# A graph network with its norm scales and biases folded into the next layer's weights, and three loops put in another order

**Profile.** How to read it: one execution, slowest core, us unless ns; L and a number is a source line. 1 busy time by engine, 2 the same in 40 slices (tenths; PEclk the granted TensorE clock), 3 DMA queues, 4 the chain that set the end, 5 groups by cost and what they waited for, 6 DMA issues and landing times. The chain is left out here.

```text
span 9821.4 us, 81829 instructions
## 1 busy us (share of the span) xinstructions
PE 3690.1 (38%) x19005; PEld 2913.1 (30%) x19005; DVE 5231.7 (53%) x14540; ACT 1628.2 (17%) x2943; POOL 5834.0 (59%) x5515
## 2 busy tenths in 40 slices
PE   7662673940544185441850027500241002420043
PEld 3651452520511175111850026400231002420043
DVE  8665555357597685976754377733864111111133
ACT  1441010311300033000330013300121000100011
POOL 1562677750077675776757710277276776777676
PEclk9876775555666566665565555655555555555555
DMA  1342224213422034220442213422121112221233
GB/s 43 110 111 60 71 80 76 52 28 69 94 49 52 14 70 90 49 52 14 68 90 48 52 25 68 87 52 46 35 52 33 29 39 45 58 43 35 44 74 70
DMA packets 1643399, 558.98 MB, mean 57 GB/s; under 512 B 1534230, under 2 KB 1574758, under 8 KB 1641382
## 3 DMA queue, kind: packets, MB, share of 16 engines
q1 hardware_dynamic: 1467174, 388.22, 18.2%
q0 software_dynamic: 176000, 168.44, 9.1%
HBM read 386.89 MB, written 169.32 MB: 57 GB/s over the span
## 5 line engine op out<-in xcount | busy, mean ns | idle before, releaser
L1812 POOL DMA_INDIRECT hz<-k_h_rows,far_idx x1008 | 1069.1, 1061 | 307.1 <-issue 307.1
L1630 PE MATMUL psw<-ident,hz 128*96 128x128 f32 x2352 | 529.7, 417 | 1271.0 <-DVEq L1427 1270.9
L1384 POOL DMA_INDIRECT bufA<-scanned_rows,end_idx x784 | 754.1, 962 | 275.3 <-issue 248.8
L1643 PEld LDWEIGHTS psm<-wz,xT 96*128 96x128 f32 x4704 | 823.1, 275 | 46.4 <-issue 45.3
L1630 PEld LDWEIGHTS psw<-ident,hz 128*96 128x96 f32 x2352 | 446.4, 198 | 1308.8 <-issue 1287.5
L1643 PE MATMUL psm<-wz,xT 96*128 96x48 f32 x4704 | 827.3, 354 | 16.5 <-ACT xT L1573 16.1
L1802 POOL DMA_INDIRECT bufC<-k_h_rows,first_end x4 | 3.8, 958 | 1253.5 <-POOLq L104 1253.5
L1812 POOL DMA_INDIRECT bufA<-k_h_rows,far_idx x560 | 622.0, 1111 | 170.6 <-issue 170.6
L1930 DVE TENSOR_TENSOR_SCAN G<-same_prev,G 128x56 f32<-128x56 f32 x672 | 149.7, 304 | 960.0 <-ACT G L1909 960.0
L859 POOL DMA_INDIRECT edges_by_src<-G,slot_i x392 | 382.9, 977 | 440.9 <-DVE slot_i L810 322.9
L1573 ACT COPY xT<-psw 96x512 f32<-96x512 f32 (+1 forms) x672 | 323.8, 533 | 1750.4 <-PE psw L1630 1736.1
(11 more groups left out here) (433 smaller groups left out, 12766.3 us busy)
## 6 DMA issues: line engine op xcount, KB each, us to landing
k_h_rows<-bufC SPq DMA_DIRECT2D x224, 336.0 KB
hz<-k_h_rows SPq DMA_DIRECT2D x224, 336.0 KB
bufD<-edges_by_src SPq DMA_DIRECT2D x140, 280.0 KB
hz<-keys_by_tile SPq DMA_DIRECT2D x28, 896.0 KB
scanned_rows<-G SPq DMA_DIRECT2D x14, 1372.0 KB
hz<-k_h_rows,far_idx POOLq DMA_INDIRECT x1008
node_rows<-G SPq DMA_DIRECT2D x28, 574.0 KB
hz<-low_digits_by_tile SPq DMA_DIRECT2D x14, 896.0 KB
```

The lines of the kernel that those rows point to most:

```text
L1384: pool.indirect_dma_start(bufA[:, b, t, 0:HC], None, d_seg[:, :], bass.IndirectOffsetOnAxis(ap=end_idx[:, at:at + 1], axis=0)).then_inc(g[ ...
L1630: last = pe.transpose(psw[0:2 * H, q, (t % 4) * P:(t % 4 + 1) * P], hz[:, b, t, :], ident[:])
L1643: done = pe.matmul(psm[:, 2 * (b % 2) + t // 8, (t % 8) * 64:(t % 8) * 64 + H], xT[:, t * P:(t + 1) * P], wz[:], start=True, stop=True)
L1812: pool.indirect_dma_start(landing[b][:, t, :], None, d_kh[:, :], far).then_inc(g[b], 16)
```

**Timings so far.**

| what | before |
|---|---|
| median of three runs | 9802.86 us (9788.63 to 9807.94) |
| the profiled execution, its span | 9823.1 us, 9821.4 us |
| mean granted clock of TensorE | 0.597 |
| PE, PEld busy | 3690.1 us (38%), 2913.1 us (30%) |
| DVE (VectorE) busy | 5231.7 us (53%) |
| ACT (ScalarE) busy | 1628.2 us (17%) |
| POOL (GpSimd) busy | 5834.0 us (59%) |
| one weights stage: first load issued, end of its last copy on VectorE, first work of the stage behind it | 6109.24, 6123.34, 6126.37 us |

**Task.**

```python
def _ln(x, g, b):
    m = x.mean(-1, keepdims=True)
    v = ((x - m) ** 2).mean(-1, keepdims=True)
    return (x - m) * jax.lax.rsqrt(v + 1e-05) * g + b
...
h = _ln(h + agg / tot[:, None], gn, bn)
logm = jnp.log(jnp.clip(node_mult, 1.0, None))
for i in range(L):                                  # L = 4
    Q = _ln(h @ Wq[i], gq[i], bq[i])
    K = _ln(h @ Wk[i], gk[i], bk[i])
    qi = Q[src]
    kj = K[dst]
    score = (qi * kj).sum(-1) + 0.1 * (edge_attr * qi[:, :RBF]).sum(-1) + logm[dst]
    smax = jax.ops.segment_max(score, src, num_segments=N)
    es = jnp.exp(jnp.minimum(score - smax[src], 20.0))
    denom = jax.ops.segment_sum(es, src, num_segments=N)
    alpha = es / (denom[src] + 1e-10)
    m = h[dst] @ Wm[i]
    aggi = jax.ops.segment_sum(alpha[:, None] * m, src, num_segments=N)
    z = jnp.concatenate([h, aggi], axis=-1) @ Wu[i]
    z = jnp.where(z > 0, z, 0.01 * z)
    h = _ln(h + z, go[i], bo[i])
return h
```

**Patch.** Five things are altered. First, gains and biases of the norms ahead of a layer are multiplied into the weights of that layer. The normed rows are stored without them, a column of ones (and the sum of the softmax weights) carries the biases, and the node stage's product also gives the row itself: z comes as 0.99 z and 0.01 z + h, so that relu of one plus the other is h + leaky(z). Its product has 96 columns instead of 48 and 98 rows instead of 96. Second, all layers' weights are made once, in `take_order`, and stored; each layer loads them. Third, the node stage of a layer uses one set of products instead of two, finishes a chunk ahead of the next variance, and ScalarE squares before its next relu. Fourth, the Q/K stage sums the squares of a chunk ahead. Fifth, the sort issues its loads in another order, and the parts of the second sort's scatters are cut differently.

```diff
@@ sort_edges, sync @@
                     load_lo(1)
-                    load_keys(1)
                     tables_out(sp, s)
                     for n in range(NCH):
                         if n + 2 < NCH:
                             sp.wait_ge(s["r_square"], n + 1)
                             load_lo(n + 2)
-                            sp.wait_ge(s["r_equal"], (n + 1) * CH)
-                            load_keys(n + 2)
-                            sp.wait_ge(sc[n % 2], (n // 2 + 1) * 16 * CH)
-                            load_pay(n + 2)
+                        if n + 1 < NCH:
+                            sp.wait_ge(s["r_equal"], n * CH)
+                            load_keys(n + 1)
+                        if n >= 2:
+                            sp.wait_ge(sc[n % 2], n // 2 * 16 * CH)
+                            load_pay(n)
@@ weights, once, in take_order (15 loads, 16 stores) @@
+        def weights_vector(v, s):
...
+            link(v.tensor_tensor(w_in, flat_qk, bc(gain_of, 2 * H), ALU.mult))
+            link(v.tensor_tensor(w_own[:, :, 0], w_u1, bc(gain_of, H), ALU.mult))
+            link(v.tensor_scalar(w_own[:, :, 1], w_own[:, :, 0], 0.01, None, ALU.mult))
+            link(v.tensor_scalar(w_own[:, :, 0], w_own[:, :, 0], 0.99, None, ALU.mult))
+            for n in range(LAYERS):
+                link(v.scalar_tensor_tensor(w_own[:, n, 1], ident[0:H, 0:H], gain_of[:, n:n + 1], w_own[:, n, 1], ALU.mult, ALU.add))
...
@@ node_step, vector @@
-                            both(lambda q: v.tensor_tensor(hz[:, b, rows[q], H:2 * H], G[:, half(n, q), 0:H],
-                                                           bc(weight[:, half(n, q)], H), ALU.mult))
+                            w = HC if leaky else H
+                            both(lambda q: v.tensor_tensor(hz[:, b, rows[q], H:H + w], G[:, half(n, q), 0:w],
+                                                           bc(weight[:, half(n, q)], w), ALU.mult))
...
-                            both(lambda q: v.tensor_tensor(tmp2[:, rows[q], 0:H], z_part(b, q, size[q]), tmp2[:, rows[q], 0:H], ALU.max))
-                            both(lambda q: v.tensor_tensor(y[q], tmp2[:, rows[q], 0:H], row[q], ALU.add))
+                            both(lambda q: v.tensor_tensor(by_pair(y[q]), z_pair(q, 1), by_pair(tmp2[:, rows[q], 0:H]), ALU.add))
+                            both.join()
                             v.sem_inc(s["u_zread"], 1)
...
+                            if ahead:
+                                finish(it, b)
                             if norm:
                                 later(variance, it, b + 1, last)
...
-                            finish(it, b)
+                            if not ahead:
+                                finish(it, b)
@@ node_step, scalar @@
-                            link(act.mul(tmp2[:, 8 * q:8 * q + k, 0:H], z_part(b, q, k), 0.01))
+                            link(act.activation(by_pair(tmp2[:, 8 * q:8 + 6 * q, 0:H]), z_pair(q, 0), ACT.Relu))
...
                             if product and not (last and b + 2 >= RING):
                                 copy(n + 2)
+                            if ahead and not (last and b + 1 == RING):
+                                square(n + 1, b + 1)
+                            if ahead and not (last and b + 2 >= RING):
+                                leak(n + 2)
@@ node_step, tensor @@
-                                wait_apart(pe, s["u_zread"], n - 1 + START)
+                                wait_apart(pe, s["u_zread"], n - (0 if leaky else 1) + START)
...
+                                        if leaky:
+                                            bank, at = (t // 4, t % 4) if t < 8 else (2 + (t - 8) // 3, (t - 8) % 3)
+                                            done = pe.matmul(psm[:, bank, at * 2 * H:(at + 1) * 2 * H],
+                                                             xT[0:KZ, t * P:(t + 1) * P], wz[0:KZ, :], start=True, stop=True)
+                                            continue
@@ qk_step, vector @@
+                    def sums(n, b):
+
+                        v.wait_ge(s["q_sq"], n + 1)
+                        link(v.tensor_reduce(var_of[b], tmp2[:, :, :].rearrange("p t (a c) -> p (t a) c", a=2), AX.X, ALU.add))
+                        v.sem_inc(s["q_var"], 1)
...
-                            v.wait_ge(s["q_sq"], n + 1)
-                            link(v.tensor_reduce(col[:, 0:2 * CH], tmp2[:, :, :].rearrange("p t (a c) -> p (t a) c", a=2), AX.X, ALU.add))
-                            v.sem_inc(s["q_var"], 1)
+                            if not last or b == 0:
+                                sums(n + 1, 1 - b)
@@ the row of stages @@
-        load_rows([(0, a["gn"]), (1, a["bn"])])
-        node_step("first", d_slot, d_h, gain=0)
-        SCAN_END, NODE_END = 60, 275
+        QK_PART = {1: (0, 250, NT), 2: (1, 200, 330)}
+        SCAN_PART = {0: (0, 0, 40)}
+        NODE_PART = {0: (0, 40, 250), 1: (1, 0, 200), 2: (1, 330, NT)}
+        node_step("first", d_slot, d_h)
         for layer in range(LAYERS):
-            half = layer if layer < 2 else None
-            behind = layer - 1 if 0 < layer < 3 else None
-            layer_weights(layer)
-            qk_step(part=None if behind is None else (behind, NODE_END, NT))
-            edge_step(half=half, digits=1 if layer == 1 else None)
+            qk_step(layer, part=QK_PART.get(layer))
+            edge_step(layer, half=layer if layer < 2 else None, digits=layer if layer < 2 else None)
             softmax_weights()
-            segment_scan(HC, part=None if half is None else (half, 0, SCAN_END))
+            segment_scan(HC, part=SCAN_PART.get(layer))
```

More of the change, by code:

```diff
@@ L135, in gnn_kernel @@
         d_h = d_kh[:, H:2 * H]
+        d_wqk = dram("weights_qk", [LAYERS, 2 * H + 1, 2, 2 * H])
+        d_wz = dram("weights_z", [LAYERS, 2 * H + 2, 2 * H])
         d_x1 = dram("x1_rows", [NP, H])
@@ L863, in sort_edges, with scratch @@
             end_phase(nc, s)
+        def scratch(at, parts, *shape):
+            size = 1
+            for n in shape:
+                size *= n
+            names = "abc"[:len(shape)]
+            return Gf[0:parts, at:at + size].rearrange(f"p ({' '.join(names)}) -> p {' '.join(names)}", **dict(zip(names[1:], shape[1:])))
+        w_qk = scratch(0, H, LAYERS, 2, H)
+        w_m = scratch(400, H, LAYERS, H)
+        w_u1 = scratch(600, H, LAYERS, H)
+        w_u2 = scratch(800, H, LAYERS, H)
@@ new lines, in gnn_kernel @@
+        w_mT = scratch(1000, H, LAYERS, H)
+        w_m2 = scratch(1200, H, LAYERS, H)
+        w_mean = scratch(1400, H, LAYERS, 2)
+        gain_of = Gf[0:H, 1410:1410 + LAYERS]
+        bias_of = Gf[0:H, 1420:1420 + LAYERS]
+        bias_row = scratch(1500, 1, LAYERS, H)
+        w_own = scratch(1700, H, LAYERS, 2, H)
+        w_agg = scratch(2100, H, LAYERS, 2, H)
+        w_in = scratch(2500, H, LAYERS, 2 * H)
+        w_rows = scratch(2900, 1, LAYERS, 2, 2 * H)
+        w_bias = scratch(3700, 1, LAYERS, 2 * H)
@@ new lines, in gnn_kernel, with weights_loads, each @@
+        w_none = Gf[0:H, 4100:4100 + 2 * H]
+        WEIGHTS = ["w_ld", "w_chain", "w_pe", "w_dve", "w_out"]
+        def weights_loads(sp, s):
+            def each(name):
+                return a[name].rearrange("l k n -> k l n")
+            for dst, src in ((w_qk[:, :, 0], each("Wq")), (w_qk[:, :, 1], each("Wk")), (w_m, each("Wm")),
+                             (w_u1, each("Wu")[0:H]), (w_u2, each("Wu")[H:2 * H]),
+                             (gain_of[:, 0:1], a["gn"].rearrange("(n l) -> n l", l=1)), (bias_of[:, 0:1], a["bn"].rearrange("(n l) -> n l", l=1)),
+                             *[(of[:, l + 1:l + 2], a[name][l:l + 1].rearrange("l n -> n l"))
+                               for of, name in ((gain_of, "go"), (bias_of, "bo")) for l in range(LAYERS - 1)],
+                             (bias_row[:, 0], a["bn"].rearrange("(l n) -> l n", l=1)),
+                             (bias_row[:, 1:LAYERS], a["bo"][0:LAYERS - 1].rearrange("(x l) n -> x l n", x=1))):
+                sp.dma_start(dst, src).then_inc(s["w_ld"], 16)
@@ new lines, in weights_stores @@
+        def weights_stores(sp, s):
+            sp.wait_ge(s["w_dve"], 4)
+            qk, z = d_wqk.rearrange("l k a n -> k l a n"), d_wz.rearrange("l k n -> k l n")
+            own, agg = [w.rearrange("k l a n -> k l (a n)") for w in (w_own, w_agg)]
+            stores = [(qk[0:H, :, 0], w_in), (qk[H:2 * H, :, 1], w_in), (z[0:H], own), (z[H:2 * H], agg),
+                      (z[2 * H:2 * H + 1], w_rows[:, :, 0]), (z[2 * H + 1:2 * H + 2], w_rows[:, :, 1]),
+                      (qk[2 * H:2 * H + 1, :, 0], w_bias), (qk[2 * H:2 * H + 1, :, 1], w_bias)]
+            for n in range(LAYERS):
+                stores += [(d_wqk[n, 0:H, 1], w_none), (d_wqk[n, H:2 * H, 0], w_none)]
+            for dst, src in stores:
+                sp.dma_start(dst, src).then_inc(s["w_out"], 16)
+            sp.wait_ge(s["w_out"], 16 * len(stores))
```

(151 more changed lines are left out.)

46 lines of the change are left out of this document (25 added, 21 removed).

**Effect.** Run time went up by 2.2%.

The changed kernel took 10017.56 us (median of four runs, 10014.52 to 10025.75) against 9798.51 us for the kernel before in the same comparison: a ratio of 1.0222, 95% interval 1.0209 to 1.0235. It is 219 us slower, where 300 us less was forecast.

A forecast was written before the change was run, and what follows sets the result against it. Four places were to decide: sort loop, layer weights, node stages and Q/K stages. With fewer scan scatters, 110 + 50 + 55 + 30 + 40 + 15 = 300 us, 9803 to about 9500; range 9400 to 9630.

The forecast's parts named there:

- The strongest way to a slower kernel: Layer node stages: doubled columns at half clock, TensorE 13 us a chunk; sort's stalls elsewhere; some 9,900 us; slower 0.02.
- the Q/K term: Four Q/K stages: sums one chunk ahead shorten the loop where the reduction waited for ScalarE; 40 us saved in four.
- The sort's low-digit rows: Sort loop: rows loaded behind scatters two chunks older arrive in time, GpSimd bounds the loop at 18 us a chunk; 110 us.
- The weights made once: Before four layers: 68 us of weights stages and some 5 of loads go, one batch costs perhaps 25; net 50 us.
- The first node stage: First node stage: loses two products of about 1.0 us a chunk over 28 chunks; 55 us saved.
- The three node stages of the layers: Layer node stages: become TensorE's at about 9 us a chunk, granted clock near 0.6; 30 us saved for the three.
- Fewer scatters in the scans: Scan: fewer scatters save 15 us.

**Why the prediction was wrong: the order in the Q/K stages.**

**The main cause.** The kernel became 219 us slower because VectorE, in the four Q/K stages, now reduces the squares of chunk n + 1 before it finishes chunk n. There are two sets of products. TensorE may write chunk n + 2 only when chunk n has been read out by that finish, and the finish now stands behind a reduction that needs the products and the squares of chunk n + 1. So the second set brings nothing: products, squares, reduction and finish run one after the other, 5.0 + 1.8 + 1.7 + 2.9 us, 11.4 us a chunk, where the kernel before took six. The four stages went from about 184 to 330 us each, 583 us in all. With that one order put back and all the rest of the change kept, the kernel took 9447.3 us, 570 us less; with that one order alone put into the kernel before, it took 10398.7 us, 584 us more than its 9814.6.

**The step that failed.** The prediction took 40 us off the Q/K stages: VectorE's reduction stood 40 of 150 us waiting for ScalarE, and summing ahead was to hide that wait. It looked at which engine waits and not at what the later signal releases. In the changed code, TensorE's wait before chunk n + 1 is for the read of chunk n - 1; the new order puts that read behind the sum of chunk n. Following that one wait round the ring gives 9 to 11 us a chunk from durations that the trace before already had (some 2.5 to 5 us for the products, 1.7, 1.6 and 2.9). The saving open to the reduction was at most the 0.49 us between the reduction and the reciprocal, 112 times, 55 us; this is read from the trace and was not tried. In place of 40 us less the four stages took 583 us more, and even with the order put back they took 748 us, 13 more than before. The strongest way to a slower kernel was looked for in the node stages, and there it was not.

**Part of the loss is the clock.** TensorE stood idle 4.5 and 4.7 us ahead of the products in the two turns shown and was granted 0.56 in this stage, against 0.76 before. The 16 products of one chunk took 2.53 us before in a stretch with a granted clock of 1.00 (2.4 GHz) and 4.98 us after in one with 0.50 (1.2 GHz). Most were at half: the median weight load of these products was 337 ns after and 192 ns before, as the instructions of the two lines show, first after, then before (min/median/max in ns):

```profile
L1881 PEld LDWEIGHTS psm<-wqk,xT x896: 189/337/339, 2376.5 to 6488.2; 97*128 97x128 f32 x180
```

```profile
L1721 PEld LDWEIGHTS psm<-wqk,xT x896: 186/192/338, 2520.5 to 6289.7; 96*128 96x128 f32 x180
```

The kernel before did not have the full clock throughout either: the products of another of its chunks took 4.85 us. Summed over the four stages, the products of the 112 chunks were busy 398 us before and 533 us after, 3.6 and 4.8 us a chunk. So about 134 us of the 583, a quarter, would be the slower clock that came with the idle time, and the rest the work in series itself. This is an estimate; no run took the two apart. That the new order brings the clock down is shown: with that order alone put into the kernel before, the clock in the Q/K stage was 0.55 (6650 to 6800 us), and with it alone put back in the changed kernel 0.76 (5780 to 5930 us).

The Trainium skill, "TensorE: Matmul & The Clock Gate", section "HAM oscillation — how this bites in real kernels", describes such a loop, there with waits for DMA, in which waits bring the clock down and so lengthen the work between them; the trace agrees, with 0.56 where TensorE waits for VectorE ahead of each chunk's products and 0.76 in the kernel before, where it hardly does. The page "Perfetto Trace Analysis" of the Trainium skill, section "Optimization Strategy", says that "the same gap repeating for a stretch of the kernel on the engine that should be saturated" can mean that buffers are short; here the gap repeats at 4.5 us, and the buffers were there but were released late.

**The bias row is not to blame.** With the 97th row (and so the bias) left out of the Q/K products the kernel took 10025 us against 10018, and a product 538 ns against 539.

**What was right, and by how much.** Without the Q/K term the prediction gave 260 us off 9803, 9543 us; the kernel with only the Q/K order put back took 9447.3 us, 367 us less than before.

- The sort's low-digit rows came late because their load stood behind a wait for the latest scatters. Forecast 110 us; the stage took 106 us less, and with the old order put back alone it took 101 us more again. After the change GpSimd never waited for a slot in the stretch read.
- The weights made once: forecast 50 net. Four stages of 17 to 18 us and a load of 4.6 us went, 19 us came in `take_order` (7 of them until its fifteen loads were issued, where 25 us were expected for all): 56.
- The first node stage: forecast 55, measured 44.
- The three node stages of the layers: forecast 30, measured 106. VectorE's work fell nearly as forecast, from 8.1 to 5.6 us a chunk (3 us less was forecast). The first two stayed near the floor that GpSimd's scatters set (210 and 200 of them at 1.34 us, 281 and 268 us; the stages took 287 and 277). But the forecast took the clock to stay near 0.6 and TensorE to need about 9 us a chunk; the clock rose to between 0.76 and 0.81. The third stage, with only 62 scatters, fell from 284.5 to 223.5 us, 8 us for each of its 28 chunks.
- Fewer scatters in the scans: forecast 15, measured 72 for edges, softmax and scans together. Which of them gave it was not tried.

**What to carry to other kernels.**

Before an operation is moved ahead in an in-order engine, write down which buffer the operations behind it release, and follow that release to whoever waits for it. With two buffers, "compute n + 1, then release n" is one buffer too few whenever computing n + 1 has to pass through all the other engines. A wait that ends at an upstream engine is no free time: it was there in the good order too, 40 us in 150, and the bound lay in the ring. And a change with many parts should be timed in parts: here 392 us of gains and a loss of 583 us stood in one diff, in stages that the trace keeps apart.

**What the runs showed of the hardware that was not expected.**

- With twice the columns the products of the layers' node stages were shorter on the mean, 316 ns against 359, in stretches where the granted clock was 0.81 instead of 0.58. TensorE was busy nearly the same share of those stretches (134 of 160 us and 172 of 200), so the busy share alone does not tell the clock. Which part of the change raised it was not tried.
- One row more in the contraction (97 instead of 96) cost nothing that the rows show: 192 columns took 539 ns with 97 rows and 538 with 96, both mostly at the low clock. Nor do two more: the weight loads of the node stages' products took 185 to 339 ns with 98 rows and 186 to 338 with 96.
